# Layer 2's transposed score mask: four full matmuls against sixteen 32x32 ones a head

**Profiler page.** One profiled execution on the slowest core, in us unless ns is written; L12 is line 12 of the kernel. 1 busy time (PEld: TensorE's weight loads), 2 busy tenths in 40 slices (PEclk: granted clock), 3 DMA queues, 4 the chain that ended last, 5 costly groups with the idle time before them and its releaser, 6 DMA issues. The chain is left out here.

```text
span 1163.7 us, 19102 instructions
## 1 busy us (share of the span) xinstructions
PE 1002.3 (86%) x5486; PEld 681.5 (59%) x5532; DVE 727.6 (63%) x2226; ACT 450.3 (39%) x734; POOL 198.0 (17%) x266
## 2 busy tenths in 40 slices
PE   3969999999997697926899999999999995899995
PEld 2748999999997586413444444444444442566663
DVE  7853455554454565635667767777777642688885
ACT  2111121121120265710444444544544442577762
POOL 5000110111100000050011111111111001155554
PEclk7879999999998899955799999999999998899998
DMA  6000000000000000004222222222223200000001
GB/s 185 1 28 19 10 19 19 10 18 18 9 0 1 9 0 0 0 8 108 55 56 55 54 54 54 54 58 64 66 60 68 66 1 3 1 27 27 27 27 37
DMA packets 32629, 40.07 MB, mean 34 GB/s; under 512 B 6352, under 2 KB 15696, under 8 KB 32592
## 3 DMA queue, kind: packets, MB, share of 16 engines
q1 hardware_dynamic: 32592, 39.61, 13.9%
HBM read 5.91 MB, written 4.19 MB: 9 GB/s over the span
## 5 line engine op out<-in xcount | busy, mean ns | idle before, releaser
L1221 DVE CUSTOM_DVE_ANT_0 junk<-bank,mask_ij 128x512 bf16<-128x512 f32 x256 | 170.7, 689 | 80.7 <-PE bank L1306 75.6
L1160 ACT ACTIVATE prob<-wide 128x1024 f32<-128x1024 f32 x128 | 128.0, 1024 | 44.5 <-PE wide L1320 44.1
L1306 PE MATMUL bank<-qk_st 96*128 96x512 f32 x256 | 122.2, 517 | 25.3 <-DVE mx L1221 15.8
L1319 PE MATMUL wide<-qk_st 128*128 128x512 f32 x256 | 116.2, 523 | 0.3 <-ACT prob L1160 0.3
L596 ACT CAST yT<-wide 128x512 fp32r<-128x512 f32 x48 | 28.1, 586 | 217.6 <-PE wide L699 162.7
L505 POOL TENSOR_SCALAR n_rstd<-n_aggr 128x4 f32<-128x4 f32 x64 | 12.6, 198 | 506.7 <-DVE n_aggr L498 494.6
L1306 PEld LDWEIGHTS bank<-qk_st 96*128 96x128 f32 x256 | 49.2, 201 | 82.5 <-DVE mx L1221 37.4
L1320 PE MATMUL wide<-mask_ji,identb 128*128 128x512 bf16 x226 | 88.8, 393 | 0.0
L58 PE MATMUL bank<-z,L3T_hi 128*128 128x256 f32 x256 | 73.8, 288 | 6.3 <-DVE z L657 6.3
L1633 PEld LDWEIGHTS bank<-Wh,pr 128*128 128x128 f32 x512 | 61.1, 196 | 23.8 <-issue 19.9
L1633 PE MATMUL bank<-Wh,pr 128*128 128x129 f32 x512 | 65.3, 282 | 10.9 <-ACT pr L1501 10.9
(11 more groups left out here) (256 smaller groups left out, 2273.3 us busy)
## 6 DMA issues: line engine op xcount, KB each, us to landing
qk_st<-qkT SPq DMA_DIRECT2D x192, 128.0 KB, 2.4
Xf<-X SPq DMA_DIRECT2D x16, 256.0 KB, 2.3
out_dram<-rc SPq DMA_DIRECT2D x16, 256.0 KB, 2.3
A<-in_adj_dram SPq DMA_DIRECT2D x1, 1024.0 KB, 5.5
w<-in_L_gnn_W_dram SPq DMA_DIRECT2D x2, 128.0 KB, 2.3
qk_st<-neg_row SPq DMA_DIRECT2D x16, 8.0 KB, 1.8
W<-in_L_gnn_W_dram SPq DMA_DIRECT2D x1, 192.0 KB, 2.4
w_sb<-in_L_gnn_w_dram SPq DMA_DIRECT2D x1, 64.0 KB, 5.0
```

What stands on the lines that cost most here:

```text
L1160: act.activation(flat(prob[jp][h][:]), wide[k % 2][:], ACT.Exp, scale=SCALE).then_inc(t_exp, 1)
L1221: dve.tensor_tensor_reduce(out=junk[k % 2][:], in0=src[:], in1=m.mask_ij[:, k % NT], scale=1.0, scalar=3.0 * MASKED, op0=ALU.add, op1=ALU.max,
L1306: pe.matmul(out[:], q_st[bp][0:3 * HD, h, i * P:i * P + P], k_st[bp][0:3 * HD, h], start=True, stop=True).then_inc(s_ps, 1)
L1319: pe.matmul(ps, k_st[bp][:, h, j * P:j * P + P], q_st[bp][:, h], start=True, stop=False)
```

**Starting point.**

- time, median of 3 runs: 1164.62 us (1164.52 to 1164.92)
- span of the profiled execution: 1163.7 us
- TensorE matmul busy: 1002.3 us (86%), 5486 instructions
- TensorE weight load busy: 681.5 us (59%), 5532 instructions
- VectorE busy: 727.6 us (63%)
- ScalarE busy: 450.3 us (39%)
- GpSimd busy: 198.0 us (17%)
- DMA queue 1: 39.61 MB, 13.9% of 16 engines

**Reference program.**

```python
def _L2_gnn_ref(h, W, adj):
    qkv = h @ W
    qkv = qkv.reshape(Bn, Nn, 3, H, HEAD_DIM).transpose(2, 0, 3, 1, 4)
    q, k, v = (qkv[0], qkv[1], qkv[2])
    mask = jnp.where(adj == 0, -jnp.inf, 0.0)
    scores = jnp.einsum('bhid,bhjd->bhij', q, k) / np.sqrt(HEAD_DIM) + mask
    attn = jax.nn.softmax(scores, axis=-1)
    out = jnp.einsum('bhij,bhjd->bhid', attn, v)
    return out.transpose(0, 2, 1, 3).reshape(Bn, Nn, OUT_DIM)
```

**Patch.** The mask is laid out anew, once, into `mask_q` (in the memory of `AhT`, which layer 1 has left): rows 32c to 32c+31 of tile j go to partitions 32j to 32j+31, slot c. The score matmuls of a `t` item end without a mask. After the second `t` item of a head, sixteen matmuls of a 32x32 block of the identity with 32 partitions of `mask_q` add the mask to all four tiles, tile j by row group j, 32 rows by column group c. The signal to ScalarE is given once a head, for both buffers.

```diff
+    m.ah_at = nc.sbuf_base
     m.AhT = [sb("AhT_hi", [P, NT, N], F32R), sb("AhT_lo", [P, NT, N], F32R)]
...
+        mask_q = nc.alloc_sbuf_tensor_at("mask_q", [P, NT, N], BF16, offset=m.ah_at)
...
             sp.dma_start(W[:], ins["L2_gnn_W"]).then_inc(w_in, 16)
+            for j in range(NT):
+                for c in range(4):
+                    sp.dma_start(mask_q[32 * j:32 * j + 32, c], m.mask_ji[32 * c:32 * c + 32, j]).then_inc(mask_in, 16)
...
                             ps = wide[k % 2][:, jj * N:jj * N + N]
-                            pe.matmul(ps, k_st[bp][:, h, j * P:j * P + P], q_st[bp][:, h], start=True, stop=False)
-                            last = pe.matmul(ps, m.identb[:], m.mask_ji[:, j], start=False, stop=True)
-                        last.then_inc(t_ps, 1)
+                            pe.matmul(ps, k_st[bp][:, h, j * P:j * P + P], q_st[bp][:, h], start=True, stop=True)
+                        if jp == JP - 1:
+                            if isinstance(s, int) and s == 3 and h == 0:
+                                pe.wait_ge(mask_in, 16 * 16)
+                            for c in range(4):
+                                for j in range(NT):
+                                    q = slice(32 * j, 32 * j + 32)
+                                    last = pe.matmul(bank[j][32 * c:32 * c + 32, :], m.identb[q, q], mask_q[q, c],
+                                                     start=False, stop=True, skip_group_check=True)
+                            last.then_inc(t_ps, JP)
```

More of the change, by code:

```diff
@@ L1020, in layer2 @@
         bn = sem("bn_applied"); b_ps = sem("bn_turned"); res1 = sem("residual1")
-        w_in = sem("w_in"); w_hi = sem("w_high"); w_lo = sem("w_low"); const = sem("const")
+        w_in = sem("w_in"); mask_in = sem("mask_in"); w_hi = sem("w_high"); w_lo = sem("w_low"); const = sem("const")
         x_f = sem("x_in_place")
```

**Effect.** Change in run time: +4.8%.

The changed kernel takes 1221.28 us (median of 5 runs, 1215.52 to 1222.76), the kernel before 1164.62: a ratio of 1.0479, 95% interval 1.0463 to 1.0495. It is slower by 57 us; the prediction was 1184 with a range of 1158 to 1212.

A forecast was written before the change was run, and what follows sets the result against it. TensorE was taken to set layer 2's pace, busy 36.94 of 40 us at full clock. Per batch 3.0 of waits less 0.7 absorbed less 1.1 saved gave 1.2 us slower, 19 us in all: 1184 us, range 1158 to 1212.

The forecast's parts named there:

- 3.0 us of new waits: TensorE in layer 2, per batch: waits added because both exponentials of a head now wait for its last mask matmul.
- 1.1 us of saved work: TensorE per batch: 3.7 us of full mask matmuls removed against 2.6 us of small ones added, about 1.1 us saved.
- 1.1, 0.2 and 1.7 us before heads 2, 1 and 3: TensorE's new waits for late exponentials before heads 2 and 1, and through ScalarE's copy of v before head 3.
- The 1.7: Before head 3: TensorE stands until 2.65 us after head 2, waiting for v's bank, with 0.96 us of work in between.
- Some 0.7 may vanish in the idle 0.82 us that the step already spends on VectorE's maxima: Some 0.7 us of the 3.0 us of new waits a batch may fall inside idle time TensorE already had.
- A mask matmul was priced at 0.23 us: Full mask matmul on TensorE: half of 0.46 us from mask to mask; sixteen removed save 3.7 us a batch.
- 0.65 us: Group of sixteen small mask matmuls on TensorE: 0.04 us each where tiles overlap, four groups costing 2.6 us a batch.
- The prediction's own way to a faster kernel: All sixteen tiles overlap fully: 0.25 us a group, 2.7 us saved a batch, waits net 2.0, 1153 us; faster 0.17.
- The sixteen transfers that lay the mask out anew: The relaid mask's transfers were to land long before its first use and cost nothing.

**Why the prediction missed, though its direction was right.**

The prediction put the change at 1184 us. For each batch it had 3.0 us of new waits, of which 0.7 would vanish in idle time, and 1.1 us of saved work: 1.2 us slower, 16 times. The change measured 1221.3. The four kernels of one scheme, in us:

| | signal for each buffer | one signal a head |
|---|---|---|
| full mask matmuls | 1164.6 (before) | 1231.5 |
| small mask matmuls | 1174.5 | 1221.3 (the change) |

**The main cause is the late signal.** With the small mask matmuls kept and a signal to ScalarE given for each buffer, the kernel took 1174.5 us: 47 of the 57 us lost are gone. With full mask matmuls and one signal a head it took 1231.5, 67 us over the kernel before. Two exponentials take 1.95 us, the next head's scores need the first one's buffer, and the list of work puts the next head's scores close behind. The time that the exponentials used to share with the second half of a head becomes TensorE's wait.

**Where the new waits fall: right, the third with a wrong sum.** The prediction put 1.1, 0.2 and 1.7 us before heads 2, 1 and 3, the last by way of ScalarE's copy of v, 3.0 in all. The trace has 1.19, 0.32 and 1.23, 2.74 in all, and names the copy of v. With that copy moved ahead of an exponential the wait of 1.2 us went, and 0.7 us came back at the exponentials. The 1.7 was 2.65 us after head 2 less 0.96 of work. But one exponential (0.98) and the copy (0.59) make 1.57, not 2.65; the trace has 1.67 from the end of head 2's masks, and 0.44 of work in it, one row score. The two errors partly cancel, which is luck.

**"Some 0.7 may vanish in the idle 0.82 us that the step already spends on VectorE's maxima": this step failed.** In the step compared, TensorE's waits at the row scores for those maxima went from 0.8 to 1.0 us instead of vanishing. The 0.82 itself only fell to 0.74. It is a local pace, not slack: a row score needs the maximum of two tiles earlier, which frees its PSUM bank, at 0.69 us each. A TensorE that comes late also brings the tiles late: VectorE stood idle 0.22 us just before, waiting for one. The other 0.27 is a new wait where the first two masks were taken out; the row score behind them starts 0.90 us after the scores, as it did with the masks (0.91), so there the saved work became a wait. VectorE's busy time, 19.34 us a step before and 19.43 after, had room all along.

**What TensorE saves: 0.7 us a step, not 1.1.** Two mis-sized terms nearly cancel. A mask matmul was priced at 0.23 us, half of the 0.46 us from one mask to the next with a score matmul between. But without masks between them, score matmuls take longer: four in a row held TensorE 1.26 us, 0.315 each. So a mask was worth about 0.15 us, 2.3 us a step, and not 3.7. The rows do not prove what stretches them; the score's weight load is recorded at 0.19 us, twice the 0.10 of the mask's, and four in a row have only each other's streams to hide behind. Against that a group of sixteen small matmuls costs 0.37 us, not 0.65 (the estimate went by eight matmuls on column groups and called them longer streams; both have 512 columns). That is 1.5 us a step, so 0.8 saved by these prices, near the 0.70 by which TensorE's busy time fell from 25.01 us. The prediction's own way to a faster kernel had 0.25 us a group, and waits of 2.0 where its terms give 2.3, so it ends at 1158 and not at 1153. The Trainium skill, in "TensorEngine Tiling (Array Packing)", section Tiling Modes, says that different tiles can load weights and multiply in parallel; the trace agrees, since sixteen end in 0.43 us where one is recorded at 0.385.

**The clock was not in the sum.** Cut layer 2 into steps from one copy of the attention output to the next: eleven full ones follow the fill of the pipeline, and four in which it drains. Five of the eleven have a mean granted clock of 0.89 or 0.94, part of them at 1.2 GHz and the rest at 2.4, and take 10.4 us more together; the kernel before has none. With full mask matmuls and one signal a head, so with such waits too, the clock stays full in all fifteen steps but the last, and that kernel's runs lie within 0.24 us; those of the change spread over 7.2. With small matmuls, a signal for each buffer and no new wait the clock still falls in two steps and rises later in the fill. So the lower clock goes with the small matmuls, and more of it with small matmuls and waits together. What about them lowers it no run here shows.

**The sixteen transfers that lay the mask out anew: nothing, as predicted.** The last is issued at 509.1 us and none takes more than 2.9 us to land; the first small matmul starts at 566.8.

Put together: the prediction had 16 times 1.2 us, 19. In a full-clock step the trace has 2.74 us of new waits, 0.2 more at the maxima and 0.70 saved, about 2.2; the step lost 2.18, eleven of them 24.0. The four draining steps lost 13.1 where 4.8 was predicted (two of them far more than a full step: in the last TensorE waits 5.2 us for exponentials instead of 1.4). The clock took 10.4 in the full steps. The fill took 5.1 more; with a signal for each buffer it took 4.9 more, with full masks and one signal 4.5, so how much of it is clock and how much waits stays open. These terms are 52.6 us; the rest of the profiled execution is 2.5 shorter, and the median lies 6 above that execution, which no profile shows.

**What to carry to other kernels.**

A batched operation that ends several buffers at once also gives up the signals in between: count what the reader did in that time before counting the saved work. When a matmul is removed, its price is what the sequence without it costs, not half of the pair's step. Idle time that another engine's pace makes in one place does not absorb waits made in another.

**What the runs showed of the hardware that was not expected.**

Small-tile matmuls have a cost by the group and almost none by the piece: eight 32x32 matmuls of 512 columns hold TensorE 0.34 us, sixteen 0.37, eight more for 0.03 us. The Trainium skill, in "TensorE: Matmul & The Clock Gate", section "Measured speedup vs the span model", gives such a pack the duration of one matmul and about 4 ns for each further tile. By an estimate from that page and the 0.385 us recorded for one, sixteen take 0.445 us. The trace agrees, with 0.43 in all.

The granted clock fell to half after 11 us in which TensorE looks busy and one gap of 0.90 us. Windows of the kernel with small matmuls and a signal for each buffer:

```profile
850.00:851.00 1.00, 1.00 (x18) 0.41 (x10) 0.79 (x3) 0.82 (x1) 0.66 (x1) 1.00 0.91 205
851.00:852.00 1.00, 0.77 (x10) 0.30 (x2) 1.00 (x5) 1.00 (x2) 0.00 (x0) 1.00 0.79 174
852.00:853.00 1.00, 0.33 (x1) 0.19 (x1) 1.00 (x3) 0.20 (x1) 0.00 (x0) 0.91 0.55 123
853.00:854.00 1.00, 1.00 (x6) 0.36 (x9) 0.51 (x3) 0.00 (x0) 0.00 (x0) 0.50 0.90 205
...
856.00:857.00 1.00, 1.00 (x10) 0.10 (x2) 0.06 (x1) 0.00 (x0) 0.61 (x1) 0.89 0.00 0
```

From 840 to 851 us TensorE is busy all the time by the records, then 0.77 and 0.33 of a microsecond, and the clock drops from 2.4 to 1.2 GHz until about 856. The kernel before has an idle stretch of 0.82 or 0.97 us at the same place in its steps and keeps its clock; what differs ahead of it are the small mask matmuls. They do not decide it alone: other full steps of the same kernel have them too, with a gap of up to 0.92 us, and keep their clock.
